# Layer normalization, gate and first query/key projection in one loop over blocks, routing behind two blocks of maxima

### Which function is being tuned?

```python
xn = _layernorm(x, axis=-1)
x = x + attn(xn, Wq, Wk, Wv, Wo) + ffn(xn, Wg, W1, W2, W3)

# attn
q, k, v = xn @ Wq.T, xn @ Wk.T, xn @ Wv.T        # q and k are then rotated
attn = softmax(where(causal, -inf, q @ k.T * 64 ** -0.5))
out = (attn @ v) @ Wo.T

# ffn
gate_logits = einsum('bsd,ed->bse', xn, Wg)      # 8 experts, the two largest are kept
gating = softmax(where(mask, gate_logits, -inf))
hidden = silu(xn @ W1[e].T) * (xn @ W2[e].T)
expert_out = hidden @ W3[e].T
return einsum('bsed,bse->bsd', expert_out, gating)
```

### Which lines change?

One loop over blocks takes the place of the two stages: on TensorE, step i does the transposes of block i (two half banks instead of one tile of two banks), the gate of block i-1, the query/key projection of block i-3 and the head transposes of block i-4. The gate's stationary side is now the weights (8 columns) and its moving side the block; the product comes out as experts by rows and is transposed back through a small VectorE copy. ScalarE copies the transposes out of PSUM instead of VectorE, and VectorE narrows them to bfloat16 instead of ScalarE. x sits in a ring of 6 tiles, loaded as they come free, where the values lie later; groups of statistics are of 2 blocks instead of 4. The half-0 head transposes use one PSUM bank instead of two. Rank matmuls read bfloat16 instead of float32. The routing runs on VectorE after the maxima of the blocks at positions 0 and 1, with 3 value projections on TensorE on each side of the rank matmuls; value projections at positions 0 and 1 are gone, and the other 26 are spread over the three positions behind. The load of the value weights comes ahead of the scatters, which follow the order of attention; each attended block waits for its own scatter only. The clearing of qa and ka on GpSimd no longer waits for x.

The diff, cut to its core; removed parts are mostly left out, as they stand in the kernel above, and the bodies of the routing, the ranks and the rotation are the old ones.

```diff
+ROUTE = 2
...
+NXT = 6
+QLAG = 3
+A_RT = A_V + NXT * 4096
...
-        xt = [at(f"xt{b}", [128, D], F32, A_QA + b * 4096) for b in range(NB)]
+        xt = [at(f"xt{i}", [128, D], F32, A_V + i * 4096) for i in range(NXT)]
...
+            def load_x(b):
+                if b >= NXT:
+                    e.wait_ge(p_xt, 2 * (b - NXT + 1))
+                    e.wait_ge(a_xnr, b - NXT + 1)
+                e.dma_start(xt[b % NXT][:], x_in[b * 128:(b + 1) * 128, :]).then_inc(d_x[b // 2], 16)
+
+            for b in range(4):
+                load_x(b)
+                if b == 1:
+                    e.dma_start(i128f[:], i128_in).then_inc(c_i128f, 16)
+            e.dma_start(wgr[:], wg_r).then_inc(c_wgr, 16)
+            for b in range(4, NXT):
+                load_x(b)
             e.dma_start(cst[:], ct_in).then_inc(c_ct, 16)
             e.dma_start(snt[:], st_in).then_inc(c_st, 16)
+            e.dma_start(rcs[:], rc_in[:, 0:304]).then_inc(c_rc, 16)
             e.wait_ge(g_zero, 1)
-            for j in range(NBLK):
-                e.dma_start(xg[j * 128:(j + 1) * 128, :], zt[:]).then_inc(d_zero, 16)
+            n_z = 0
+            for b in range(NXT, NB):
+                load_x(b)
+                for _ in range(4):
+                    if n_z < NBLK:
+                        e.dma_start(xg[n_z * 128:(n_z + 1) * 128, :], zt[:]).then_inc(d_zero, 16)
+                        n_z += 1
...
+            e.dma_start(rcb[:], rc_in[:, 304:560]).then_inc(c_rcb, 16)
             e.wait_ge(g_zero, 1)
             for r in range(2):
                 rows = slice(64 - r * 64, 128 - r * 64)
...
                 e.memset(ka[rows, :].bitcast(F32).rearrange("p (h t) -> p h t", h=NH)[:, r::2, :], ONES2
                          ).then_inc(g_ones, 1)
                 e.wait_ge(g_ones, 2 * r + 2)
+            m = 0
+            for n in range(NC_LN):
+                e.wait_ge(v_xn, 8 + 2 * n)
+                cast_w3(m)
+                m += 1
+            e.wait_ge(v_xb, NB)
+            e.wait_ge(p_gt, NB)
+            e.wait_ge(d_zero, 16 * NBLK)
+            for k in range(5):
+                e.dma_start(wv[k][:], wv_l[:, k * 1024:(k + 1) * 1024]).then_inc(d_wv, 16)
+            e.wait_ge(p_qk, NB)
+            for k in range(5, KC):
+                e.dma_start(wv[k][:], wv_l[:, k * 1024:(k + 1) * 1024]).then_inc(d_wv, 16)
+            e.wait_ge(v_rt, 2)
+            e.wait_ge(a_xnr, NB)
             e.memset(va_bh[:, :, :, 64], 1.0).then_inc(g_ones, 1)
...
+            for n in range(NB):
+                b = ORDER[n]
                 for k in range(2):
                     e.indirect_dma_start(
                         xg[:, :], bass.IndirectOffsetOnAxis(ap=slots[:, k * NB + b:k * NB + b + 1], axis=0),
                         xnr[:, b * D:(b + 1) * D], None).then_inc(d_scat, 16)
-                e.wait_ge(d_scat, 16 * 2 * (b + 1))
-                if b >= 3 and b % 2 == 1 and b < 15:
+                e.wait_ge(d_scat, 16 * 2 * (n + 1))
+                if n >= 3 and n % 2 == 1 and n < 15:
                     cast_w3(m)
                     m += 1
-                if b == 2:
-                    for k in range(KC):
-                        e.dma_start(wv[k][:], wv_l[:, k * 1024:(k + 1) * 1024]).then_inc(d_wv, 16)
...
+            def turn_x(b):
+                e.wait_ge(v_xn, b + 1)
+                for hf in range(2):
+                    if b >= 1:
+                        e.wait_ge(a_xnf, 2 * b + hf - 1)
+                    o = (5 + hf) * 512
+                    for kc in range(4):
+                        r = e.transpose(pp[:, o + kc * 128:o + (kc + 1) * 128],
+                                        xt[b % NXT][:, (hf * 4 + kc) * 128:(hf * 4 + kc + 1) * 128], i128f[:])
+                    r.then_inc(p_xt, 1)
+
             def gate(b):
-                e.wait_ge(v_xnf, b + 1)
+                e.wait_ge(a_xnf, 2 * (b + 1))
+                if b >= 1:
+                    e.wait_ge(v_gs, b)
                 for kc in range(KC):
...
+                    r = e.matmul(gate_t[b % 2], wgr[:, kc * 8:(kc + 1) * 8],
+                                 xnf[b % 2][:, kc * 128:(kc + 1) * 128], start=kc == 0, stop=kc == KC - 1)
+                r.then_inc(p_gt, 1)
+
+            def gate_back(b):
+                e.wait_ge(v_gs, b + 1)
+                e.transpose(pp[:, 3584 + b * 8:3592 + b * 8], gsb[b % 2][:],
+                            i128f[0:8, 0:8]).then_inc(p_gate, 1)
+
+            def ranks():
...
+                r.then_inc(p_rank, 1)
 
             reg_e = [e.alloc_register(f"blk{i}") for i in range(NBLK)]
-            e.wait_ge(a_xn, NB)
-            e.wait_ge(v_xnf, NB)
             e.wait_ge(c_i128b, 16)
-            e.wait_ge(c_tri, 16)
-            e.wait_ge(v_rt, 2)
 
             def head_transposes(half, b):
                 m = half * NB + b
                 e.wait_ge(v_rp, m + 1)
-                if m > 1:
+                if half == 0 and m > 0:
+                    e.wait_ge(a_qt, m)
+                elif half == 1 and b > 1:
                     e.wait_ge(a_qt, m - 1)
-                tp = pp[:, (4 + m % 2) * 512:(5 + m % 2) * 512].bitcast(BF16)
+                bank = 4 + (m % 2) * half
+                tp = pp[:, bank * 512:(bank + 1) * 512].bitcast(BF16)
                 for i in range(8):
                     r = e.transpose(tp[:, i * 128:(i + 1) * 128], qkr[m % 2][:, i * 128:(i + 1) * 128], i128b[:])
                 r.then_inc(p_qt, 1)
 
...
+            def project_block(half, b):
+                m = half * NB + b
+                if b >= 2:
+                    e.wait_ge(v_rps, m - 1)
+                for n in range(2):
+                    o = (m % 2) * 1024 + n * 512
+                    for k in range(KC):
+                        r = e.matmul(pp[:, o:o + 512],
+                                     xn[:, k * T + b * 128:k * T + (b + 1) * 128],
+                                     wqk[:, k * 1024 + n * 512:k * 1024 + (n + 1) * 512],
+                                     start=k == 0, stop=k == KC - 1)
+                r.then_inc(p_qk, 1)
+
+            for i in range(NB + QLAG + 1):
+                if i < NB:
+                    turn_x(i)
+                if 0 <= i - 2 < NB:
+                    gate_back(i - 2)
+                if 0 <= i - 1 < NB:
+                    gate(i - 1)
+                if 0 <= i - QLAG < NB:
+                    if i == QLAG:
+                        e.wait_ge(d_wqk, 64)
+                    e.wait_ge(v_xb, i - QLAG + 1)
+                    project_block(0, i - QLAG)
+                if i - QLAG - 1 >= 0:
+                    head_transposes(0, i - QLAG - 1)
...
                         e.wait_ge(a_v, NB)
+                        e.wait_ge(g_ones, 5)
+                        e.wait_ge(v_rt, 2)
+                    if p == ROUTE and half == 0:
+                        e.wait_ge(d_wv, 16 * KC)
+                        while n_v < 3:
+                            project_v(n_v)
+                            n_v += 1
+                        ranks()
+                        while n_v < 6:
+                            project_v(n_v)
+                            n_v += 1
+                        n_route = n1
                     if i >= 0:
                         e.wait_ge(d_mr[i % 8], 32 * (half * 2 + i // 8 + 1))
                     for h in range(NH):
...
                                     max_rows(half, p - 1)
                             if c < n_t:
                                 turned(half, i, h, c)
-                            if half == 0 and i < 0 and n1 * 4 // 11 > n_v and n_v < 2 * NB:
-                                if n_v == 0:
-                                    e.wait_ge(d_wv, 16 * KC)
+                            if (half == 0 and ROUTE <= p and i < 0
+                                    and 6 + (n1 - n_route) * 26 // 72 > n_v and n_v < 2 * NB):
                                 project_v(n_v)
                                 n_v += 1
...
+            def deviation(g):
+                e.wait_ge(v_var, g + 1)
+                e.activation(lnst[:, 32 + g * 2:34 + g * 2], lnst[:, 48 + g * 2:50 + g * 2],
+                             AF.Sqrt).then_inc(a_sd, 1)
+
             def rows(b):
                 e.wait_ge(v_xn, b + 1)
-                e.copy(xnr[:, b * D:(b + 1) * D], xt[b][:]).then_inc(a_xnr, 1)
+                e.copy(xnr[:, b * D:(b + 1) * D], xt[b % NXT][:]).then_inc(a_xnr, 1)
 
             def cols(b):
...
+                for hf in range(2):
+                    e.wait_ge(p_xt, 2 * b + hf + 1)
+                    if b >= 2:
+                        e.wait_ge(p_gt, b - 1)
+                        e.wait_ge(v_xb, b - 1)
+                    e.copy(xnf[b % 2][:, hf * 512:(hf + 1) * 512],
+                           pp[:, (5 + hf) * 512:(6 + hf) * 512]).then_inc(a_xnf, 1)
 
             def head_evicts(half, b):
                 m = half * NB + b
                 e.wait_ge(p_qt, m + 1)
```

(182 more changed lines are left out.)

164 lines of the change are left out of this document (58 added, 106 removed).

### What did one profiled run look like?

How to read it: one execution, slowest core, us unless ns; L and a number is a source line. 1 busy time by engine, 2 the same in 40 slices (tenths; PEclk the granted TensorE clock), 3 DMA queues, 4 the chain that set the end, 5 groups by cost and what they waited for, 6 DMA issues and landing times.

```text
span 2219.4 us, 43557 instructions; the slowest of 8 cores (2196.7 to 2219.4 us)
## 1 busy us (share of the span) xinstructions
PE 1953.6 (88%) x17112; PEld 1400.3 (63%) x17112; DVE 1041.0 (47%) x1972; ACT 736.5 (33%) x1429; POOL 242.0 (11%) x352
## 2 busy tenths in 40 slices
PE   3988979998789988996999999999998999599860
PEld 3954436864357855995999998999997444234320
DVE  4567699648999722221222222222222455355644
ACT  1424227975159955331333333333332000000000
POOL 1052200000010000010010101010100000011105
PEclk9999999999899999997999999999999999899985
DMA  9946694348156487978878786878784578999998
GB/s 247 209 102 134 145 112 78 70 70 104 30 107 106 88 262 224 160 145 202 162 146 162 144 168 138 163 144 167 139 171 172 166 260 268 329 316 324 313 315 272
DMA packets 131016, 390.45 MB, mean 176 GB/s; under 512 B 13812, under 2 KB 48116, under 8 KB 123780
## 3 DMA queue, kind: packets, MB, share of 16 engines
q0 software_dynamic: 38880, 172.09, 44.7%
q1 hardware_dynamic: 67524, 142.69, 20.0%
q10 hardware_dynamic: 24416, 72.88, 9.7%
HBM read 449.63 MB, written 130.94 MB: 262 GB/s over the span
## 4 chain that ended last, share of the span: by engine, by line
PE 71%; DMA 15%; DVE 10%; issue 2%; ACT 2%; POOL 0%; SPq 0%; ACTq 0%; POOLq 0%; DVEq 0%
PE pp L707 32%; PE pp L737 11%; DVE cmx L1033 6%; DMA hq<-hid_d 6%; PE pp L509 5%; PE pp L584 4%; PE pp L545 3%; PE pp L571 3%; DMA hid_d<-hst 3%; PE pp L647 3%; PE pp L531 3%; PE pp L689 2%; PE pp L456 2%; DMA w<-w_b 1%; DMA xt<-x 1%
## 5 line engine op out<-in xcount | busy, mean ns | idle before, releaser
L707 PE MATMUL pp<-w,xgT 128*128 x6864 | 801.3, 273 | 1.0 <-DVE rs L1092 1.0
L707 PEld LDWEIGHTS pp<-w,xgT 128*128 128x128 bf16 x6864 | 655.1, 98 | 71.6 <-issue 1.5
L1102 DVE TENSOR_TENSOR hid<-sil,pp 128x256 bf16<-128x256 f32 (+1 forms) x440 | 182.2, 415 | 644.0 <-ACT sil L835 644.0
L737 PE MATMUL pp<-w,hq 128*128 x1716 | 388.3, 389 | 57.7 <-DMA hq<-hid_d 32.1
L1033 DVE TENSOR_REDUCE cmx<-pp 128x1 f32<-128x512 f32 (+3 forms) x640 | 350.6, 601 | 82.5 <-PE pp L545 41.6
L737 PEld LDWEIGHTS pp<-w,hq 128*128 128x128 bf16 x1716 | 169.7, 100 | 276.0 <-issue 87.0
L801 ACT ACTIVATE pt<-pp 128x512 bf16<-128x512 f32 (+3 forms) x640 | 300.3, 539 | 130.6 <-PE pp L587 80.0
L835 ACT ACTIVATE sil<-pp 128x256 f32<-128x256 f32 (+1 forms) x440 | 166.5, 379 | 529.4 <-PE pp L707 528.8
L545 PE MATMUL pp<-ka,qa 128*128 128x512 bf16 (+3 forms) x640 | 221.7, 363 | 38.9 <-DVE cmx L1033 29.2
L584 PE MATMUL pp<-qa,ka 128*128 128x128 bf16 x2176 | 217.2, 220 | 2.1 <-DMA qa<-mr_d 2.1
L1128 DVE TENSOR_TENSOR yac<-yac,pp 128x512 f32<-128x512 f32 x234 | 157.5, 686 | 111.1 <-PE pp L737 109.1
(11 more groups left out here) (112 smaller groups left out, 1278.4 us busy)
## 6 DMA issues: line engine op xcount, KB each, us to landing
w<-w_l POOLq DMA_DIRECT2D x176, 512.0 KB, 17.0
w_b<-w_l POOLq DMA_DIRECT2D x44, 1024.0 KB, 9.6
w<-w_b ACTq DMA_DIRECT2D x34, 1024.0 KB, 13.2
hid_d<-hst SPq DMA_DIRECT2D x110, 256.0 KB, 10.9
hq<-hid_d SPq DMA_DIRECT2D x36, 768.0 KB
hq<-hid_d SPq DMA_DIRECT2D x36, 640.0 KB
y_d<-yac ACTq DMA_DIRECT2D x18, 1024.0 KB, 23.9
w<-w_b SPq DMA_DIRECT2D x10, 1024.0 KB, 32.5
```

Of the source, the lines that this page charges most:

```text
L707: r = e.matmul(pp[:, po:po + 256], xgT[:, k * SLOTS + i * 128:k * SLOTS + (i + 1) * 128], w12[c % 2][k][:, bass.ds(v, 256)], start=k == 0, ...
L737: r = e.matmul(pp[:, bank * 512:(bank + 1) * 512], hq[n_quad % 3][:, ho:ho + 128], w3[s % 2][c][:, bass.ds(v, 512)], start=c == 0, stop=c ...
L1102: e.tensor_tensor(hid[n % 4][:].rearrange("p (j s) -> p j s", j=2)[:, 0:w, :], sil[n % 2][:].rearrange("p (j s) -> p j s", j=2)[:, 0:w, :] ...
```

### What were the times without the change?

| | |
|---|---|
| time, median of 3 runs | 2237.4 us (2219.62 to 2248.43) |
| profiled execution, slowest core's span | 2219.4 us (core 5; its cores 2196.7 to 2219.4) |
| PE busy over the span | 1953.6 us (88%) |
| DVE / ACT / POOL busy over the span | 1041.0 / 736.5 / 242.0 us |
| PE and DVE busy in 80 to 100 us (gate stage) | 18.83 and 9.63 us of 20 |
| PE and DVE busy in 120 to 140 us (routing) | 11.17 and 8.06 us of 20, granted clock 0.75 |
| PE and DVE busy in 180 to 200 us (projection) | 20.00 and 18.38 us of 20 |
| DVE per block: statistics / normalization | two of 0.68 / 0.81 us |
| ACT per block: xnr / xn / four head evictions | 1.04 / 1.04 / 2.3 us |

### What did the forecast say?

TensorE and VectorE, both nearly full, were to bound the loop at about 8 us a block; scores 41 us earlier minus 8 us given back made 33 us net, so 2203 us, range 2178 to 2228.

### What happened to the run time?

The kernel now needs 0.74% more time.

The changed kernel took 2244.23 us (median of 21 runs, 2235.09 to 2476.94) against 2226.24 us for the kernel before in the same runs; the ratio is 1.0074 with a 95% interval of 1.0053 to 1.0096. It is slower by 0.7%, some 17 us.

A forecast was written before the change was run, and what follows sets the result against it.

The forecast's parts named there:

- scores that start 41 us earlier: Start of attention, behind the new loop: first scores near 166 us instead of 207, 41 us gained.
- 8 us given back: Maxima and routing: 4 us for V projections lost from the first two blocks' waits, some 4 us for ranks and routing.
- everything behind is unchanged: All stages behind the first maxima and the routing: no time gained or lost there.
- a period of 8 us: New loop: about 8 us per block, with TensorE and VectorE both nearly full; 16 blocks are 128 us.
- the first projection at 32 us: Start of the loop: first projection waits for x, the query/key weights and three turns, until about 32 us.
- scores at 166: End of the loop: 16 blocks of 128 us from about 32 us, then a 6 us tail; scores near 166 us.
- TensorE needed less than said: New loop: TensorE 7.6 to 8.3 us a block for transposes, projection, head transposes and a gate of 1.8 to 2.5.
- The sum: New loop, work per block by engine: TensorE 7.6 to 8.3 us, VectorE 7.1 us, ScalarE 4.4 us.
- The other side: New loop: strongest way toward no gain, waits from engines handing blocks around in fixed order; 2236 us, no separate chance given.
- a period of 10 us: New loop: if waits stretch the period to 10 us, scores start at 198 us and only 1 us is left.

### Why was the prediction wrong?

The prediction said 2203 us, 33 us faster, from scores that start 41 us earlier and 8 us given back (2237.4 less 33 is 2204). Measured was a ratio of 1.0074, about 17 us slower.

**The step that failed is "everything behind is unchanged", a term of nothing for all stages behind the first maxima.** The exponentials of the first half of attention took 250.6 us instead of 201.1 (mean over the cores): 49.5 us, and that alone turns the gain into a loss. The cause is a burst of DMA. With routing and scatter moved back, GpSimd reaches the second query/key load at 315 us with spaced waits already fulfilled, and issues 4 loads of 0.5 MB and 8 casts of 1 MB within 6 us. The next two 4 KB stores of row maxima, on SyncE's queue, took 33 and 42 us instead of 1.3; VectorE waited 37.3 us for the single tile they come from, TensorE 31.8 us for VectorE, and its granted clock fell to 0.66 and 0.55 in the stretches in which it stood. With only this burst put into the old kernel, the stage took 242.8 us and the kernel 1.0179 times its time; with the burst taken out of the new kernel it took 202.3 to 202.7.

**How much of it is the single tile.** In the changed kernel TensorE stood 42.6 us longer in this stage than before (means over the cores): 31.4 us more for the row tile, 9.8 more in waits that the profile calls "issue". Its work itself took some 7 us longer, at a mean granted clock of 0.91 instead of 0.99. With four row tiles and the same transfers the stage took 232.7 us, so the tile is worth 18 us. In the 31.6 us that stayed, the "issue" waits are 22 us more than before, and the work took 7.5 us longer, at a clock of 0.95. By their times these waits are late instructions: each of the 62 over 0.8 us (eight cores) ends 0.8 to 1.6 us after a packet of the instruction queue has moved.

**Why a small store takes 33 us.** Of its eight 512 B packets six moved within 10 us and the last two 32.5 us after the issue. SyncE's queue, in which they stood behind the loads of the position before, came on one step in 4.3 to 5.1 us, and the casts' packets of 32 KB took 4.7 us each. The page "DMA: Bandwidth & Descriptors" of the Trainium skill (section on queues, rings and completion order) says that a DMA engine turns between the queues a packet at a time, and that the write that raises a semaphore lands only after every earlier write of that engine, across its queues. With the first rule the trace agrees, as a step of the small queue is as long as one large packet of the other (4.3 to 5.1 us against 4.7). What the second adds was not separated here: the semaphore writes came 0.04 us to one step behind the data.

**The loop.** The forecast was a period of 8 us, the first projection at 32 us, and scores at 166. TensorE needed less than said: 6.9 us a block, as the transposes took 1.04 us instead of 1.8 and the gate 1.91. But x did not come: two blocks took 19.9 us while x was being loaded, the first projection ran at 49.6, and the scores started at 176.1 (mean). From the first projection to the scores it took 127 us, and the forecast allowed 134: 10 us a block in the first part and 6.9 in the last average out near the 8 that were said, by luck. The first projection was 17 us late, and the rest won 7 back. The waits of the changed kernel from 0 to 180 us show the way from x to TensorE (total us, times, longest): VectorE computes the statistics of coming blocks ahead of the small gate copy, in order, so a late x holds up the copy, and TensorE waits for that.

```profile
DVE bns L977 <- DMA xt<-x: 30.6, 7, 7.6
PE pp L500 <- DVE gsb L1005: 20.0, 5, 5.4
```

The sum had no term for DMA, although each x load stood on its queue with four zero writes of 256 KB behind the one before, and the DMA share was 1.00 to 1.03 from 80 to 120 us. With one zero write for each load and no casts in the loop, two blocks took 15.1 us and the scores started at 159.3; the first projection, at 46.2 instead of 48.7 (means), hardly moved.

**The stage of maxima and routing.** Said: 8 us given back. Measured: 3.0 (80.3 against 77.3 us). The routing does fit under the V projections.

**The other side.** The prediction named a period of 10 us as the danger. It came true while x was loaded, and was not what made the kernel slower.

**What a better placement is worth.** Taking the burst apart gave a ratio of 1.0001 (0.9983 to 1.0019), not the gain of the earlier start. The moved casts cost 12 us in the second half, where four went out within 2 us and six more 25 us later: TensorE waited 11.5 us for the row tile again. They cost 13 in the W1 and W2 products, and W3 took 11 more, 9 of them in waits for the hidden rows, for a reason that stays open. With the loop lightened too it was 0.9992 (0.9964 to 1.002). None of the variants was faster than the old kernel by more than the interval of its ratio.

### What carries over to other kernels?

When a stage is moved on one engine, follow the in-order queue of every engine that waits for it: a load whose pace came from waits bunches as soon as the waits are fulfilled early, and a small transfer that someone waits for soon suffers from it. More buffers for it gave back 18 of 49.5 us here, taking the bulk away from beside it 48. A sum over compute engines alone is not a forecast where the DMA share is near 1; write the bytes of each stage beside its time. Moving bulk transfers out of a stage's way is only a gain if the stage that takes them has room.

### What did the runs show of the hardware?

A 4 KB store was reported after 33 and 42 us while 4 loads of 0.5 MB and 8 or more casts of 1 MB of another queue were under way, against 1.3 us without such a burst. The store's queue moved on by one step in 4.3 to 5.1 us, next to packets of 32 KB that took 4.7 us each.

In the same stretch TensorE ran out of instructions: up to 6.4 us at a time, 23.0 us in the stage in the mean with four row tiles and 10.7 us with one, against 0.9 us before the change. Each such gap over 0.8 us ended 0.6 to 1.6 us after a 16 KB packet of the instruction queue.

Eight FP32 transposes of 128x128 took 1.95 us in the old gate stage, at a granted clock of 1.00, and 1.04 us in the new loop between dense bfloat16 products, at 1.00 as well. In the new loop they took 1.94 us too, at 34.34 us, after TensorE had stood for 7.2 us and at a granted clock of 0.50 (the lower of its two levels, 1.2 GHz). Why the old stage is as slow at 1.00 was not isolated.

Issuing a zero write from SyncE took 0.43 us at the least, and single ones in the loop took up to 6.2 us: one x load at 84 us was followed by four of them that took 8 us to issue (6.22, 0.43, 0.45 and 0.72), so the next x load was issued only at 92. The lines are SyncE's timeline of the changed kernel (start us, issue us).

```profile
83.73 0.33 SPq L259 DMA_DIRECT2D xt<-x  x1
84.10 7.96 SPq L277 DMA_DIRECT2D xg<-zt  x4
92.16 0.54 SPq L259 DMA_DIRECT2D xt<-x  x1
```
